# Stack rows sent in two halves of the heads, each with a signal of its own, and the instruction orders laid anew

**Trace summary.** One profiled execution on the slowest core, in us unless ns is written; L12 is line 12 of the kernel. 1 busy time (PEld: TensorE's weight loads), 2 busy tenths in 40 slices (PEclk: granted clock), 3 DMA queues, 4 the chain that ended last, 5 costly groups with the idle time before them and its releaser, 6 DMA issues.

```text
span 139.8 us, 3445 instructions; the slowest of 8 cores (137.2 to 139.8 us)
## 1 busy us (share of the span) xinstructions
PE 110.5 (79%) x943; PEld 90.3 (65%) x953; DVE 98.7 (71%) x317; ACT 71.0 (51%) x181; POOL 69.2 (49%) x79
## 2 busy tenths in 40 slices
PE   0197948966989999999999999999987895987000
PEld 0064627644868887798787968989767794667000
DVE  3924687454999568558985696884876686887981
ACT  4043514342115876967575636567769757436050
POOL 7999100601995688333261964363858934233000
PEclk9999995999999999999999999999999999999655
DMA  1997100053500033000510000000000010000102
GB/s 38 272 270 250 46 0 7 8 142 93 178 34 4 9 92 142 2 7 13 165 57 0 12 0 0 5 7 2 2 5 0 0 42 5 0 0 0 40 0 77
DMA packets 5940, 7.08 MB, mean 51 GB/s; under 512 B 417, under 2 KB 4769, under 8 KB 5922
## 3 DMA queue, kind: packets, MB, share of 16 engines
q1 hardware_dynamic: 5778, 6.77, 16.0%
q10 hardware_dynamic: 144, 0.10, 0.5%
HBM read 3.07 MB, written 0.52 MB: 26 GB/s over the span
## 4 chain that ended last, share of the span: by engine, by line
PE 50%; DVE 22%; issue 12%; DMA 8%; ACT 4%; DVEq 1%; POOL 1%; SPq 0%; ACTq 0%; POOLq 0%
PE bank L634 5%; PE bank L591 5%; PE bank L655 5%; PE bank L596 5%; DMA qk_st<-hl 4%; PE bank L639 4%; DMA pack<-params 4%; DVE mx L1363 3%; PE bank L477 3%; PE bank L724 3%; DVE x_in L1474 2%; PE bank L558 2%; DVE st L1280 2%; PE bank L599 2%; PE bank L696 2%
## 5 line engine op out<-in xcount | busy, mean ns | idle before, releaser
L1363 DVE TENSOR_REDUCE mx<-bank 128x2 f32<-128x512 f32 (+1 forms) x48 | 30.5, 680 | 4.9 <-PE bank L591 2.6
L1008 ACT ACTIVATE shared<-bank 128x512 f32<-128x512 f32 x48 | 27.1, 596 | 13.4 <-PE bank L639 5.8
L1778 POOL TENSOR_SCALAR_AFFINE_SELECT shared<-shared 128x1024 f32<-128x1024 f32 x16 | 17.4, 1092 | 16.5 <-ACT shared L1008 16.5
L724 PE MATMUL bank<-w_hl,x_hl 128*128 128x256 f32 x96 | 15.6, 280 | 0.0
L596 PE MATMUL bank<-qk_st 126*128 126x256 f32 x64 | 13.8, 310 | 0.3 <-DVE mx L1363 0.3
L634 PE MATMUL bank<-qk_st 128*128 128x256 f32 x64 | 13.6, 312 | 0.0
L724 PEld LDWEIGHTS bank<-w_hl,x_hl 128*128 128x128 f32 x96 | 13.6, 188 | 0.0
L1065 ACT ACTIVATE ve<-mv,eps_tile 128x2 f32<-128x2 f32 x16 | 4.7, 295 | 14.6 <-DVE mv L1286 14.6
L591 PE MATMUL bank<-qk_st 126*128 126x128 f32 x64 | 12.0, 309 | 0.0
L655 PE MATMUL bank<-shared,v_aug 128*32 128x256 f32 x128 | 10.6, 390 | 0.7 <-POOL shared L1778 0.7
L1760 POOL MEMSET qk_st<- 128x4096 f32 x3 | 10.5, 3512 | 0.4 <-POOLq L1966 0.4
(11 more groups left out here) (144 smaller groups left out, 254.1 us busy)
## 6 DMA issues: line engine op xcount, KB each, us to landing
qk_st<-hl SPq DMA_DIRECT2D x12, 256.0 KB
pack<-params SPq DMA_DIRECT2D x1, 780.0 KB, 11.8
pack<-params SPq DMA_DIRECT2D x1, 705.0 KB, 10.9
shared<-xt SPq DMA_DIRECT2D x2, 256.0 KB, 5.1
x_in<-x SPq DMA_DIRECT2D x2, 256.0 KB, 7.7
out<-u_lin SPq DMA_DIRECT2D x4, 128.0 KB, 1.9
pack<-params SPq DMA_DIRECT2D x1, 385.0 KB, 7.2
qk_st<-m_hl SPq DMA_DIRECT2D x16, 8.0 KB
```

The source lines that it names most:

```text
L724: last = mm(dst, x1_hl[b % 2][:, part, t * P:(t + 1) * P], w_hl[:, w_part, cols], start=False, stop=(part, w_part) == (0, 1))
L1008: run(dst, src, ACT.Exp, scale=SCALE).then_inc(b_used.sem, 1)
L1363: vec.tensor_reduce(dst, query_bank(b, slot)[:, :].rearrange("p (g x) -> p g x", g=heads), AX.X, ALU.max).then_inc(a_used.sem, 1)
L1778: gp.affine_select(out=blocks, in_=blocks, compare_op=ALU.is_ge, fill=0.0, base=0, pattern=[[0, 2 * G], [1, P]], channel_multiplier=-1).th ...
```

**Old kernel.**

- time, median of 3 runs: 142.03 us (141.19 to 142.09)
- the profiled execution: its own time, and the span of its slowest core: 141.38 us, 139.8 us
- spans of the eight cores: 137.2 to 139.8 us
- busy TensorE matmul / weight load: 110.5 us (79%) / 90.3 us (65%)
- busy VectorE / ScalarE / GpSimd: 98.7 (71%) / 71.0 (51%) / 69.2 us (49%)
- stack DMAs: 12 of 256 KB
- the chain that ended last, by engine: PE 50%, DVE 22%, issue 12%, DMA 8%, ACT 4%

**Computes.**

```python
x = layernorm(x + linear_attention(x))      # phi = elu + 1, causal running sums, hidden 64
# softmax attention, 16 heads of 8, rotary on queries and keys, causal
q_in = rope(x)
q, k, v = q_in @ Wq.T + bq, q_in @ Wk.T + bk, x @ Wv.T + bv
attn = softmax(where(causal, q @ k.T / sqrt(8), -inf))
x1 = layernorm(x + (attn @ v) @ out_proj_w.T + out_proj_b) * ln1_w + ln1_b
# 8 experts, the two with the largest gates
gates = softmax(x1 @ gate_w.T + gate_b)
moe = sum over the top 2 of gate_e * (x1 @ expert_w[e] + expert_b[e])
x = layernorm(x + layernorm(x1 + moe) * ln2_w + ln2_b)
```

**Modification.** Features are permuted on the host so that heads 0 to 7 lie in partitions 0 to 63 of `hl` and heads 8 to 15 in partitions 64 to 127. Each stack DMA becomes two of half the size, and each half of the heads has a signal of its own: units 0 to 5 of a sequence wait for the first half, units 6 to 11 for the second. The bytes stay the same. The order of steps is laid anew on all engines; below is the part up to the first units of the scores, and in the later lists some neighbouring steps change places (of TensorE, VectorE, ScalarE and GpSimd alike).

```diff
+HEADS_AT = (slice(0, HH), slice(HH, H))
...
-        stack_landed = [signal(f"stack_landed{b}", NSTACK, 16) for b in range(NB)]
+        stack_landed = [[signal(f"stack_landed{b}_{g}", NSTACK, 16) for g in range(2)] for b in range(NB)]
...
-                rows = [qk_st[i][row:row + ROW_STEP * (HD - 1) + 1:ROW_STEP, :, :, :].rearrange("d h n t -> d (h n t)").bitcast(F32)
-                        for row in (ROWS_HI, ROWS_MID, ROWS_LO)]
-
-                sp.dma_start(rows[0], hl[k][:, 0:3:2, :].bitcast(F32)).then_inc(stack_landed[b].sem, 16)
+
+                def rows(row, g):
+                    return qk_st[i][row:row + ROW_STEP * (HD - 1) + 1:ROW_STEP, HEADS_AT[g], :, :].rearrange(
+                        "d h n t -> d (h n t)").bitcast(F32)
+
+                def part(parts, g):
+                    return hl[k][g * P // 2:(g + 1) * P // 2, parts, :].bitcast(F32)
+
+                for g in range(2):
+                    sp.dma_start(rows(ROWS_HI, g), part(slice(0, 3, 2), g)).then_inc(stack_landed[b][g].sem, 16)
                 sp.wait_ge(lo_ready.sem, lo_ready.at(b))
-                for dst, parts in ((rows[1], slice(0, 4, 3)), (rows[2], slice(1, 3))):
-                    sp.dma_start(dst, hl[k][:, parts, :].bitcast(F32)).then_inc(stack_landed[b].sem, 16)
+                for g in range(2):
+                    for row, parts in ((ROWS_MID, slice(0, 4, 3)), (ROWS_LO, slice(1, 3))):
+                        sp.dma_start(rows(row, g), part(parts, g)).then_inc(stack_landed[b][g].sem, 16)
...
             stack_rows(0)
+            expert_bias()
             stack_rows(1)
             maxima_rows(0, 0)
             maxima_rows(0, 1)
-            expert_bias()
...
-                if u == 0:
-                    pe.wait_ge(stack_landed[b].sem, stack_landed[b].at(0))
-                    if b == 0:
-                        pe.wait_ge(above_set.sem, above_set.at(0))
-                        pe.wait_ge(b_out_ready.sem, b_out_ready.at(0))
+                if u % HALF == 0:
+                    pe.wait_ge(stack_landed[b][u // HALF].sem, stack_landed[b][u // HALF].at(0))
+                if b == 0 and u == 0:
+                    pe.wait_ge(above_set.sem, above_set.at(0))
+                    pe.wait_ge(b_out_ready.sem, b_out_ready.at(0))
...
             lin_keys(0)
+            value_bias_turned()
             lin_values(0)
             lin_output(0)
+            value_bias_out()
+            lin_scores(1)
             first_warm(9)
-            lin_scores(1)
             inputs(0)
-            value_bias_turned()
+            first_warm(2)
             lin_keys(1)
-            first_warm(2)
             queries_keys(0)
             lin_values(1)
+            values(0)
+            inputs(1)
             lin_output(1)
-            values(0)
-            value_bias_out()
-            inputs(1)
             queries_keys(1)
             first_warm(5)
             a_unit(0, 0, 0)
...
-                    act.wait_ge(stack_landed[b - 2].sem, stack_landed[b - 2].at(0))
+                    for g in range(2):
+                        act.wait_ge(stack_landed[b - 2][g].sem, stack_landed[b - 2][g].at(0))
...
             lin_o(0)
+            value_bias()
             mask()
             root0(0)
             inputs(0)
+            root0(1)
             keys_by_token(1)
-            root0(1)
             high_parts(0)
-            value_bias()
+            values(0)
             lin_o(1)
-            values(0)
             inputs(1)
...
             denominator_terms(0)
             feature_map(1)
             denominators(0)
+            key_sums(1)
+            denominator_terms(1)
             lin_residual(0)
             statistics0(0)
+            output_bias()
             moments0(0)
-            key_sums(1)
-            denominator_terms(1)
             norm0(0)
             rotary(0)
+            lin_residual(1)
             lin_mask(1)
-            lin_residual(1)
             statistics0(1)
...
     def head_last(a):
-        return a.reshape((H, HD) + a.shape[1:]).swapaxes(0, 1).reshape(a.shape)
+        return a.reshape((2, HH, HD) + a.shape[1:]).swapaxes(1, 2).reshape(a.shape)
```

More of the change, by code:

```diff
@@ L768, in _ @@
             b_unit(0, 0, 1)
+            a_unit(1, 1, 1)
             inputs(2)
-            a_unit(1, 1, 1)
             b_unit(0, 0, 2)
@@ L780, in _ @@
             b_unit(0, 2, 1)
+            values(2)
             a_unit(1, 2, 1)
-            values(2)
             b_unit(0, 2, 2)
+            weighted(0, 1)
+            maxima_turned(1, 0)
             b_unit(0, 3, 0)
-            maxima_turned(1, 0)
+            b_unit(0, 3, 1)
             a_unit(1, 2, 2)
-            weighted(0, 1)
             a_unit(1, 3, 0)
-            b_unit(0, 3, 1)
+            b_unit(0, 3, 2)
             a_unit(1, 3, 1)
             a_unit(1, 3, 2)
-            b_unit(0, 3, 2)
+            a_unit(2, 0, 0)
@@ L793, in _ @@
             weighted(0, 2)
             maxima_turned(1, 1)
-            a_unit(2, 0, 0)
-            a_unit(2, 0, 1)
+            weighted(0, 3)
             b_unit(1, 0, 0)
             b_unit(1, 0, 1)
-            weighted(0, 3)
-            a_unit(2, 0, 2)
             inputs(3)
-            b_unit(1, 0, 2)
-            b_unit(1, 1, 0)
             by_token(0, 0)
             by_token(0, 1)
+            b_unit(1, 0, 2)
+            a_unit(2, 0, 1)
+            b_unit(1, 1, 0)
+            a_unit(2, 0, 2)
@@ L806, in _ @@
+            context_turned(0)
+            a_unit(2, 1, 0)
+            queries_keys(3)
+            output(0)
             b_unit(1, 1, 1)
-            queries_keys(3)
             b_unit(1, 1, 2)
-            a_unit(2, 1, 0)
+            weighted(1, 0)
+            a_unit(2, 1, 1)
             b_unit(1, 2, 0)
-            context_turned(0)
-            weighted(1, 0)
-            output(0)
             b_unit(1, 2, 1)
-            a_unit(2, 1, 1)
+            a_unit(2, 1, 2)
+            values(3)
@@ L816, in _ @@
+            weighted(1, 1)
+            a_unit(2, 2, 0)
+            maxima_turned(2, 0)
             b_unit(1, 2, 2)
-            values(3)
-            a_unit(2, 1, 2)
-            a_unit(2, 2, 0)
             b_unit(1, 3, 0)
-            b_unit(1, 3, 1)
-            maxima_turned(2, 0)
-            weighted(1, 1)
+            x1_turned(0)
             a_unit(2, 2, 1)
             a_unit(2, 2, 2)
+            b_unit(1, 3, 1)
             a_unit(2, 3, 0)
-            x1_turned(0)
+            a_unit(2, 3, 1)
@@ L828, in _ @@
             b_unit(1, 3, 2)
-            a_unit(2, 3, 1)
             a_unit(2, 3, 2)
             a_unit(3, 0, 0)
+            a_unit(3, 0, 1)
+            logits(0)
             weighted(1, 2)
+            maxima_turned(2, 1)
             b_unit(2, 0, 0)
-            maxima_turned(2, 1)
             b_unit(2, 0, 1)
-            a_unit(3, 0, 1)
+            weighted(1, 3)
             a_unit(3, 0, 2)
             b_unit(2, 0, 2)
-            weighted(1, 3)
             b_unit(2, 1, 0)
+            a_unit(3, 1, 0)
@@ L841, in _ @@
             b_unit(2, 1, 1)
-            a_unit(3, 1, 0)
-            logits(0)
-            b_unit(2, 1, 2)
+            a_unit(3, 1, 1)
             by_token(1, 0)
             by_token(1, 1)
-            a_unit(3, 1, 1)
+            b_unit(2, 1, 2)
             a_unit(3, 1, 2)
+            a_unit(3, 2, 0)
+            context_turned(1)
             weighted(2, 0)
+            maxima_turned(3, 0)
             b_unit(2, 2, 0)
+            output(1)
             b_unit(2, 2, 1)
+            a_unit(3, 2, 1)
@@ L852, in _ @@
+            b_unit(2, 2, 2)
             experts(0, 0)
-            maxima_turned(3, 0)
-            b_unit(2, 2, 2)
+            weighted(2, 1)
             b_unit(2, 3, 0)
-            weighted(2, 1)
-            context_turned(1)
             b_unit(2, 3, 1)
[L859 to L863, removed]
             a_unit(3, 2, 2)
             a_unit(3, 3, 0)
+            b_unit(2, 3, 2)
+            experts(0, 1)
@@ L866, in _ @@
+            b_unit(3, 0, 0)
             weighted(2, 2)
-            b_unit(3, 0, 0)
             b_unit(3, 0, 1)
@@ L871, in _ @@
             experts(0, 2)
+            x1_turned(1)
             b_unit(3, 0, 2)
             maxima_turned(3, 1)
-            x1_turned(1)
             weighted(2, 3)
@@ L877, in _ @@
             logits(1)
+            by_token(2, 0)
             b_unit(3, 1, 0)
-            by_token(2, 0)
+            by_token(2, 1)
             b_unit(3, 1, 1)
-            by_token(2, 1)
             b_unit(3, 1, 2)
+            context_turned(2)
             weighted(3, 0)
-            context_turned(2)
             b_unit(3, 2, 0)
@@ L888, in _ @@
             experts(1, 0)
+            experts(1, 1)
             b_unit(3, 2, 2)
@@ L891, in _ @@
             b_unit(3, 3, 0)
-            experts(1, 1)
             b_unit(3, 3, 1)
+            experts(1, 2)
             b_unit(3, 3, 2)
-            experts(1, 2)
             x1_turned(2)
             experts(1, 3)
```

(153 more changed lines are left out.)

**After the run.** The edit cost 0.93% of the run time.

The change makes the kernel slower: 143.56 us against 142.08 us (medians of 11 runs each), a ratio of 1.0093 with a 95% interval of 1.0047 to 1.0139. Medians are of all runs, while a ratio is taken over the fast runs of both kernels alone and leaves out those in which a slower state of the chip lengthened the time, so the two can differ a little. The profiled execution took 143.56 us, with spans of 139.2 to 142.0 us (137.2 to 139.8 before).

A forecast was written before the change was run, and what follows sets the result against it. The prediction took TensorE to bound the kernel from about 40 to 100 us. It summed 1.1 us from the halves and 0.7 us from clock and bias to 1.8 us off 142.03: 140.2 us, between 138.3 and 142.2.

The forecast's parts named there:

- the bias step as a gain: Start of sequence 0: the value bias leaves the path before and behind the query and key projection, giving 0.2 us.
- The clock: Nine warm-ups in the idle stretch before 22 us: query and key projection 0.3 to 0.5 us shorter at full clock.
- The halves: First unit of sequence 0 released by half the stack: at most 1.1 us saved; later units gain nothing.
- The other reorderings: The remaining moves in the order of steps, counted as zero, with a wide margin.
- The way to a slower kernel: Twelve more issues, 7.7 us of SyncE, delay maxima rows and later stacks; tail waits more: 143.5 us; slower 0.11.
- The forecast of 1.8 us less: Ahead of the first unit: 1.1 us from the halves plus 0.7 us from clock and bias, off 142.03 us.
- The sign: Whole kernel: faster by over 1% at chance 0.58, within 1% at 0.31, slower at 0.11.

**Why the prediction was wrong.**

The main cause of the measured outcome is one step of the new TensorE list: the turn of the value bias, put ahead of the value product of linear attention. It waits for the third piece of the parameters. TensorE runs its list in order, so everything behind stood for 1.3 to 3.5 us, and on seven of eight cores the granted clock then fell to the lower level. With that step alone moved behind the output product, the changed kernel took 140.29 us instead of 143.56 us; with that step alone put ahead in the old kernel, it took 145.74 us instead of 142.01 us, a ratio of 1.0309.

- **The step that failed: the bias step as a gain.** The prediction had the value bias leave the path and give 0.2 us back, and put no price on a wait at its new place. It did leave its old place, but it waits for its operand at the new one. Compared with the changed kernel with that step moved, the first unit of the scores came 3.7 us later after the keys of linear attention, 23.5 against 19.8 us: 2.3 us is the wait (3.6 against 1.3 us up to the value product), 1.2 us the slower stretch behind it (19.7 against 18.5 us); the medians of the parts add up to a little less than that of the whole. The size could have been read before the run. This is the third piece in the DMA issues of the kernel before (size, us from issue to landing):

```profile
pack<-params SPq DMA_DIRECT2D x1, 705.0 KB, 10.9
```

Its issue lies in a group that begins at 3.48 us, so it lands at about 14.4 us or later; the value product began at 11.8 to 13.7 us on the eight cores. And in the kernel before ScalarE already stood for it on seven of eight cores, 0.2 to 1.8 us, until 14.4 to 15.3 us. On four cores TensorE's warm-ups (L461) waited 0.8 to 1.5 us in turn for what ScalarE makes of it (`above_b`). That cost nothing visible, since behind the warm-ups TensorE waited 0.5 to 2.2 us for VectorE on every core (L550). Core 7, the wait of ScalarE and two lines of TensorE:

```profile
ACT above_b L954 <- DMA pack<-params: 1.8, 1, 1.8
16.01 2.10 PE L461 MATMUL bank<-above_b,ident_b 128*128 128x512 bf16 x9 [1.51 <-ACT above_b L954]
...
19.47 0.41 PE L550 MATMUL bank<-pack,xh 128*128 128x128 f32 x2 [0.49 <-DVE q_in L1339]
```

The Trainium skill, "DMA: Bandwidth & Descriptors", section "Rules for kernel authors", advises issuing a DMA early and waiting on its semaphore late, with work in between. These runs agree for the one place that was tried: the wait behind the output product instead of ahead of the value product is worth 2.8 us.

- **The clock.** The change moves nine warm-up matmuls into an idle stretch, and the prediction expected full clock behind them, where three of eight cores had half clock before. That holds where the wait is absent: with the bias step moved, all eight cores held 1.00 up to 24 us, and one fell at 27.8 us. In the kernel as changed the clock fell ahead of the warm-ups on seven cores, and on four of them the warm-ups ran in good part at half clock themselves: nine took 3.14 us on core 0 against 2.12 us at full clock. Five unused products put into the wait kept full clock to 20 us on seven of eight cores and brought the first unit about 1 us earlier. The Trainium skill, "TensorE: Matmul & The Clock Gate", Part 1, describes a clock gate with two levels, 1.2 and 2.4 GHz, and the lower one as the state after idling. The trace agrees: on core 0 the granted clock was 1.00 in the first 2 us of the wait and 0.50 behind it.

- **The halves.** The prediction gave the two half transfers up to 1.1 us at the first unit, and that was the right size there: from the first issue of a stack to the first unit, 7.7 us became 6.3 us in the old lists. As time it was wrong when alone: with the halves and the old lists the kernel took 142.31 us, a ratio of 1.0027 (0.9988 to 1.0066), since the stretch from the first unit to the end grew from 106.0 to 107.0 us or more. With the new lists and the bias step moved, the ratio is 0.9896 with the halves and 1.0006 without them. The Trainium skill, "DMA: Bandwidth & Descriptors", section "Rules for kernel authors", says of two transfers to disjoint partition halves not to bother, as they serialize on the same engines. Here the halves are read from two halves of the partitions and written to the same ones. With the old lists the measurement agrees, at 1.0027. With the new lists and the bias step moved it differs, and the measurement decides.

- **The other reorderings, counted as zero.** With the bias step moved, the stretch from the first unit to the end took 105.6 us, 0.4 us less than before: close to zero, but as the difference of two larger terms. From the start of the last score unit to the end it took 32.7 instead of 34.1 us; from the first unit to that point, 72.9 instead of 71.9 us, with the first maximum 2.0 us after the first unit instead of 0.9 us. Without the halves, these lists gave a ratio of 1.0006.

- **The way to a slower kernel** was named wrongly: twelve more issues on SyncE, later stacks and a tail order that waits more. With all twelve issues and the bias step moved the kernel is faster than before, TensorE waits for no stack, and the tail behind the last score unit is 1.4 us shorter.

The forecast of 1.8 us less was near what the change gives without its one bad step: the ratio of 0.9896 is 1.5 us less. That nearness is in part luck, as the forecast had all of it ahead of the first unit: after the keys of linear attention the unit came 0.9 us earlier (19.8 instead of 20.7 us), and the 0.4 us behind it had been put at zero. The sign was lost to a step that was read for the work it moves, and not for what it waits for.

**What to carry to other kernels.**

When a step is moved earlier on an engine that runs in order, look up when its last operand lands, by issue time and time to landing in the profile, and compare that with the start of the step it is put ahead of: here a 0.3 us operation cost 2.8 us. Count what follows such a wait at the lower clock too. A transfer split into parts with signals of their own can free its first consumer earlier, but that is not yet time saved: here the halves alone gave nothing and the lists alone gave nothing, and together, with the bias step moved, they gave 1.0%. The profiles show where the halves alone lost their lead (0.5 us ahead of the first maximum, 0.5 us behind the last score unit), and that the lists alone wait for whole stacks; why the lists suit the halves so well was not taken apart further.

**What the hardware showed that was not expected.**

The landing of that piece of the parameters differs between cores and executions of the same transfers: the turn of the value bias behind it began at 14.2 to 15.5 us on the eight cores of the changed kernel, and at 14.0 to 16.4 us on those of the old kernel with that step put ahead. A wait for it therefore costs most on whichever core is last.

Every core of every kernel fell to half clock near its end, from 127 us on. Ahead of that a late fall, beginning between 110 and 121 us, came on no core of the kernel before or of the changed kernel with the bias step moved, on one of eight with the whole change, on two with the halves alone, on three with the added products, and on four each with the new lists alone and with the bias step alone put ahead in the old kernel. With the halves alone the two cores that fell took 1.1 us longer from the first unit to the end than the other six (108.1 against 107.0 us). What decides which core falls late was not settled.
